# Dealing 32 ScalarE weight scalings over nine attention steps instead of five, in a cross attention and mixture-of-experts kernel

**Profile.** How to read it: one execution, slowest core, us unless ns; L and a number is a source line. 1 busy time by engine, 2 the same in 40 slices (tenths; PEclk the granted TensorE clock), 3 DMA queues, 4 the chain that set the end, 5 groups by cost and what they waited for, 6 DMA issues and landing times.

```text
span 236.9 us, 6269 instructions
## 1 busy us (share of the span) xinstructions
PE 220.4 (93%) x1855; PEld 210.1 (89%) x1855; DVE 183.3 (77%) x437; ACT 130.7 (55%) x361; POOL 146.0 (62%) x165
## 2 busy tenths in 40 slices
PE   7997999999799979799799999999999999999995
PEld 6795889999698969698699998988999999999994
DVE  3699979988989998999965866777666665766784
ACT  2414655774976587465587765444555555555430
POOL 6968445663489868997875365756663333697130
PEclk9999999999999999999999999999999999999999
DMA  3999999999930001001231032112333300001726
GB/s 116 299 158 348 391 283 319 385 378 380 381 113 14 25 11 34 25 11 45 60 87 43 23 91 70 58 34 68 94 103 90 83 21 26 22 23 30 260 71 202
DMA packets 25954, 31.25 MB, mean 132 GB/s; under 512 B 2572, under 2 KB 17328, under 8 KB 25794
## 3 DMA queue, kind: packets, MB, share of 16 engines
q1 hardware_dynamic: 20380, 24.63, 34.1%
q0 software_dynamic: 2432, 4.77, 6.7%
q10 hardware_dynamic: 3110, 1.47, 2.1%
HBM read 16.26 MB, written 14.85 MB: 131 GB/s over the span
## 4 chain that ended last, share of the span: by engine, by line
PE 56%; DVE 21%; issue 7%; ACT 5%; POOL 4%; DMA 3%; DVEq 2%; ACTq 0%; POOLq 0%; SPq 0%
PE bank L1146 23%; PE bank L1165 11%; PE bank L1018 8%; PE bank L1065 6%; DVE qk L1298 4%; DVE pv L365 3%; PE bank L1073 2%; ACT w_sb L773 2%; DMA pv<-expert_out 2%; PE bank L1130 1%; PE bank L1027 1%; DVE g_tile L1516 1%; PE bank L996 1%; DMA expert_out<-yo,xs 1%; DVEq L1513 1%
## 5 line engine op out<-in xcount | busy, mean ns | idle before, releaser
L689 POOL DMA_INDIRECT expert_out<-yo,xs x36 | 36.6, 1017 | 34.9 <-DVE yo L1534 16.5
L365 POOL TENSOR_TENSOR pv<-probs,ctx_sb 128x1408 f32<-128x1408 f32 x14 | 40.1, 2866 | 21.1 <-DVE probs L1349 21.1
L629 POOL DMA_INDIRECT routed<-rows,pos x32 | 35.7, 1115 | 16.8 <-DMA routed<-rows,pos 7.6
L1146 PE MATMUL bank<-xsT,g_tile 128*128 128x128 f32 x312 | 42.0, 278 | 1.3 <-DVE g_tile L1516 1.3
L1165 PE MATMUL bank<-w_sb,hid 128*128 x312 | 41.5, 276 | 0.1
L1146 PE MATMUL bank<-xsT,v_tile 128*128 128x128 f32 x312 | 41.2, 275 | 0.0
L1146 PEld LDWEIGHTS bank<-xsT,g_tile 128*128 128x128 f32 x312 | 37.9, 192 | 2.9 <-DVE g_tile L1516 2.5
L1516 DVE TENSOR_TENSOR g_tile<-g_sb,g_scale 128x512 f32 x39 | 27.0, 695 | 16.7 <-issue 9.8
L1165 PEld LDWEIGHTS bank<-w_sb,hid 128*128 128x128 f32 x312 | 38.0, 192 | 0.4 <-issue 0.4
L1298 DVE TENSOR_TENSOR qk<-bank,ctx_ig 128x2048 f32<-128x2048 f32 x16 | 36.5, 2284 | 2.1 <-ACT ctx_ig L715 1.5
L1146 PEld LDWEIGHTS bank<-xsT,v_tile 128*128 128x128 f32 x312 | 38.0, 192 | 0.0
(11 more groups left out here) (197 smaller groups left out, 323.4 us busy)
## 6 DMA issues: line engine op xcount, KB each, us to landing
routed<-pad_rows SPq DMA_DIRECT2D x4, 2080.0 KB, 20.2
xs<-routed SPq DMA_DIRECT2D x39, 65.0 KB, 2.0
g_sb<-in_L_ffn_w_dram SPq DMA_DIRECT2D x1, 2048.0 KB, 12.8
g_scale<-in_L_ffn_s_dram SPq DMA_DIRECT2D x1, 2048.0 KB, 17.4
v_sb<-in_L_ffn_wv_dram SPq DMA_DIRECT2D x1, 2048.0 KB, 28.6
pv<-expert_out SPq DMA_DIRECT2D x3, 512.0 KB, 4.8
x_sb<-in_x_dram SPq DMA_DIRECT2D x4, 256.0 KB, 5.6
ctx_sb<-in_ctx_dram SPq DMA_DIRECT2D x4, 256.0 KB, 6.0
```

Source lines behind the costliest of these rows:

```text
L365: return eng.tensor_tensor(pv[:, b, g0:g1, :, :], probs[:, b, :, g0:g1].rearrange("p h g -> p g h").unsqueeze(3).to_broadcast([P, many, H, ...
L629: pool.indirect_dma_start(out=routed[:, :], out_offset=bass.IndirectOffsetOnAxis(ap=pos[:, m % TOP, m // TOP:m // TOP + 1], axis=0), in_=r ...
L689: pool.indirect_dma_start(out=expert_out[:, :], out_offset=bass.IndirectOffsetOnAxis(ap=xs_i[:, t % XB, P:P + 1], axis=0), in_=yo[:, t % X ...
L1146: mm = nc.tensor.matmul(psum[:, n * P:n * P + P], weights[:, c % 2, n * P:n * P + P], xsT[:, c % 2, :], start=True, stop=True)
```

**Old kernel.**

| | before |
|---|---|
| median of 3 runs | 239.88 us (239.87 to 240.32) |
| profiled execution, its own time | 238.62 us |
| its span | 236.9 us |
| PE busy | 220.4 us, 93% |
| DVE busy | 183.3 us, 77% |
| ACT busy | 130.7 us, 55% |
| POOL busy | 146.0 us, 62% |
| the 32 scalings (ACT, line 773) | 391 to 416 ns each, first at 41.8 us, last at 92.6 us |
| chain that ended last | PE 56%, DVE 21%, issue 7%, ACT 5% (line 773: 2%), POOL 4% |

**Computes.**

```python
x = x + xattn(layernorm(x), ctx, ctx, Wq, bq, Wk, bk, Wv, bv, Wo, bo)   # scores: 16 x 16 heads of each token
h = layernorm(x)
gate, idx = top_k(softmax(h @ router_w), 2)
v   = h @ (wv[e] * sv[e])                   # e: the token's experts
y   = gelu(h @ (w[e] * s[e]))
out = (v * y) @ (w1[e] * s1[e])             # w1[e]: 512 x 128
x = x + sum over the two experts of gate * out
```

**Patch.** Before, the steps 3, 6, 7, 10 and 11 held 4, 8, 6, 8 and 6 scalings. After, the steps 3, 4, 5, 7, 8, 9, 11, 12 and 13 hold 4, 3, 3, 3, 2, 4, 3, 2 and 4 at the same place of the step, and the steps 7 and 11 two more at an earlier place, ahead of the copy of the scores (`scoresT`). The steps 6 and 10 hold none. The 32 operations are the same.

```diff
--- before.py
+++ after.py
@@ -298,8 +298,9 @@
             sem(n) for n in ("cleared", "tokens_set", "token_step", "whose_ready", "kept_psum"))
 
         POOL_SET, EPS_SET = 17, 8
-        SHARES = {3: 4, 6: 8, 7: 6, 10: 8, 11: 6}
-        assert sum(SHARES.values()) == E * FC
+        SHARES = {3: 4, 4: 3, 5: 3, 7: 3, 8: 2, 9: 4, 11: 3, 12: 2, 13: 4}
+        MORE = {7: 2, 11: 2}
+        assert sum(SHARES.values()) + sum(MORE.values()) == E * FC
         AHEAD = 2
         POOL_KEYS = 11
         NORM, LOGITS, PLACES = 6, 7, 8
@@ -727,6 +728,8 @@
                         residual(a[0])
                         second_mean(a[0])
                         second_squares(a[0])
+                    if g * G + j in MORE:
+                        value_scales(MORE, g * G + j, sum(SHARES.values()))
                     if a := group_at(g, j, LOGITS):
                         normed(a[0], G // 2)
                     if a := tile_at(g, j, 0):
@@ -752,7 +755,7 @@
                             act.wait_ge(s_psum, t - (G - 1))
                         nc.scalar.copy(xnT[:, quarter_of(j, -2), :], bank[0][:, 0:P]).then_inc(xnT_ready, 1)
                     if g * G + j in SHARES:
-                        value_scales(g * G + j)
+                        value_scales(SHARES, g * G + j)
                     if a := group_at(g, j, NORM):
                         normed(a[0], 0, G // 2)
                     if a := tile_at(g, j, 2):
@@ -762,13 +765,13 @@
                     if a := group_at(g, j, PLACES):
                         gates_in(a[0])
 
-                def value_scales(now):
+                def value_scales(shares, now, first=0):
 
                     if now == min(SHARES):
                         act.wait_ge(ld_w1, 16)
                         act.wait_ge(sv_ready, 1)
-                    first = sum(SHARES[n] for n in SHARES if n < now)
-                    for c in range(first, first + SHARES[now]):
+                    first += sum(shares[n] for n in shares if n < now)
+                    for c in range(first, first + shares[now]):
                         chunk = w1_sb[:, c * P:c * P + P]
                         nc.scalar.activation(chunk, chunk, ACT.Copy, scale=sv_col[:, c:c + 1]).then_inc(w1_scaled, 1)
 
```

**After the run.** Slower: a run takes 0.59% more time than it did.

The change made the kernel slower. Ten runs after it have a median of 241.59 us (240.71 to 242.04), ten runs before it 240.06 us (239.48 to 240.60); the ratio is 1.0059 with a 95% interval of 1.004 to 1.0077, so about 1.5 us. When the same kernel was timed again later, beside new runs of the kernel before, the ratio was 1.0039 (1.0015 to 1.0064).

What follows compares the result with a forecast made beforehand. Two alternating attention chains, TensorE with ScalarE and VectorE with GpSimd, were taken to bound the kernel, GpSimd's absorbing the gains. Gained 1.0 + 1.0, absorbed 2.0, perhaps 0.1 us left: 239.8 us, range 238.8 to 240.2.

Steps and rivals of the forecast that it cites:

- The freed time on TensorE: Step 6, likewise 10: output projection about 1.6 us earlier without the lump; about 1.0 us left at the transposes of qk.
- Its absorption behind GpSimd in steps 12 and 13: Step 12 waits 2.39 us for GpSimd's shift; in step 13 VectorE, 0.3 us earlier, still ends its pv share behind GpSimd's.
- GpSimd's chain to that shift starts from VectorE's softmax of step 6, which the lump never held back: Step 8: ScalarE waits 1.16 us for GpSimd's shift before normalising and copying zT, so step 6's gain is absorbed.
- The sum: gained 1.0 + 1.0, absorbed 2.0, so about 0: Attention steps: both TensorE gains, 1.0 us each, are absorbed behind GpSimd; perhaps 0.1 us left, 239.8 us.
- The scalings fit into ScalarE's idle time: Steps 4, 5, 8, 9, 12, 13: scalings fall mostly into ScalarE's idle; three in step 4, about 0.97 us, just fit before zT.
- The range, 238.8 to 240.2 us: Whole kernel: range around the predicted 239.8 us; faster by over 0.2% 0.30, within 0.2% 0.60, slower 0.10.
- The strongest way to the other side: Step 13: VectorE reaches its pv before GpSimd, taking 0.81 instead of 3.01 us; up to 2 us kept, 237.9 us.

**Why the prediction was wrong.**

**The main cause.** The change made the kernel slower, 241.59 against 240.06 us and in a second comparison 240.69 against 239.77 us, and it costs time in two places. In step 8 an indirect write of GpSimd takes 1.56 instead of 1.15 us and delays the chain to the second layernorm by about 0.4 us, in both profiled executions of the changed kernel. In step 12 TensorE idles 2.27 instead of 1.48 us, and in both profiled executions its clock then falls to half for over 3 us, a slow stretch. By their mean granted clock (0.984 to 0.986, where a single slow stretch gives 0.990 to 0.993), 10 of 24 runs had such a second slow stretch; they are 1.0 to 1.1 us longer than the runs with one. With the scalings of steps 6 and 7 put back into their lumps and TensorE's idle filled with eight products that nobody reads, the kernel took 239.95 us against 239.77 us before, and among runs with the same number of slow stretches it was within 0.06 us of the kernel before.

**The freed time on TensorE: right, a little smaller.** The prediction said that without the lump of eight scalings TensorE would start its output projection about 1.6 us earlier and then wait for VectorE's product. In step 6 TensorE's idle of 1.59 us ahead of it is gone, and it waits 0.45 us for qk instead. Counted from the output product of step 0, that of step 6 comes 1.45 us earlier. Its next large piece, the transposes of qk, was to keep about 1.0 us and keeps 0.84 us; VectorE was to gain about 0.5 us and gains 0.63 us.

**Its absorption behind GpSimd in steps 12 and 13: right.** The distance from TensorE's output product of step 8 to that of step 12 is 25.94 us after and 25.97 us before. VectorE's share of the value product began 0.22 instead of 0.52 us behind GpSimd's and took 3.32 instead of 3.01 us; it ended 0.69 us behind GpSimd's end, as before (0.68 us). The Trainium skill, "SBUF — State Buffer", section "Who interferes with whom", says that a `tensor_tensor` with both inputs in SBUF contends with GpSimd's reads and that the order of issue decides who blocks. The trace agrees: the product that began behind GpSimd's took 3.32 us and ended behind it, and the same product takes 0.81 us where GpSimd's does not run.

**"GpSimd's chain to that shift starts from VectorE's softmax of step 6, which the lump never held back": the step failed.** The start of the chain was indeed unmoved, but its length was taken as fixed. VectorE comes to its next products about 0.6 us sooner, and the indirect write in the chain, which in the kernel before began 0.33 us ahead of VectorE's product, now begins 0.27 us behind it. It takes 1.55 to 1.57 us in the five traces of kernels that have the scalings of steps 6 and 7 dealt out or left out and 1.15 us in the three that have their lumps of 8 and 6. TensorE's step 0 to 8 takes 47.43 to 47.56 us in the five and 47.01 to 47.04 us in the three. That the dealing of these steps causes it is shown; that VectorE's value product is what stretches the write is read from the overlap, and was not isolated. The overlap is regular: in the trace before, the four indirect writes that began 0.5 to 2.2 us ahead of the end of such a product took 1.42 to 3.00 us and ended 0.85 to 0.95 us behind it, and the stretched write of step 8 ends 1.01 us behind the product beside it.

**"The sum: gained 1.0 + 1.0, absorbed 2.0, so about 0": the step failed too, by leaving a term out.** Absorbed time was counted as free, and TensorE's clock had no term. The time came back as a longer idle of TensorE at one place: 2.27 us ahead of the output product of step 12, of which 1.48 us had been there before. In the profiled execution the clock fell from 2.4 to 1.2 GHz behind it, and the distance from step 12 to step 13 grew from 6.19 to 7.72 us. With this idle filled and all else as after the change, none of ten runs had two slow stretches, and none of ten with lumps of 8 and 6 scalings back in steps 10 and 11 (idle 1.45 us). Without the scalings, however, the idle was 2.28 us and none of ten runs had two either, so the idle goes with a higher chance of the fall and does not decide it alone. The Trainium skill, "TensorE: Matmul & The Clock Gate", section "Part 1: The HAM clock gate (the "warmup" mystery)", says that a monitor gates the clock by how busy TensorE has been, and that it does not start anew with the kernel, so that the moment of a change differs from run to run. The varying moment fits: with only the scalings of steps 10 and 11 dealt out the idle is the same 2.27 us, and 4 of 10 runs had two slow stretches, the profiled one not. That the clock follows how busy TensorE has been fits the fall behind the idle of step 12, but not every fall: in the changed kernel's trace it also fell at 14 us, with TensorE busy in full from 6 us on.

**The scalings fit into ScalarE's idle time: right where it was shown.** Step 4, the tightest, keeps its distance: zT starts 5.44 us after that of step 3, before (43.52 to 48.96 us) and after (44.55 to 49.99 us). Leaving out all 32 scalings gave no time back; that kernel took 241.60 us. That the other steps had room for theirs was not shown one by one.

**The range, 238.8 to 240.2 us: too narrow on the upper side.** It had no place for a clock that falls. The strongest way to the other side had been sought only in a gain.

**What stays open.** The first comparison gave 1.5 us, the second 0.9 us. The two causes give 0.4 us and, as a mean over the runs, 0.3 to 0.6 us (4 of 12 and 6 of 12 runs at 1.0 to 1.1 us). With the idle filled and the write of step 8 still stretched the ratio was 1.0014, and with both causes gone 1.0015, so the plain times do not resolve the 0.4 us; it rests on the traces and on the comparison within groups. With only the scalings of steps 10 and 11 dealt out the second slow stretch cost 0.65 us and not 1.0. The rest is that fewer runs of the changed kernel have no slow stretch: 2 of 24, against 17 of 54 of the kernel before. Single slow stretches are found in runs of every kernel; in the four traces that show one ahead of step 12 it lies at 14 to 26 us, ahead of anything the change touches. Whether this share is chance was not settled. The kernel without scalings took 241.60 us without a run of two slow stretches, and its runs with none are 1.6 us above those of the kernel before (241.06 against 239.46 us); why is open too.

**What to carry to other kernels.**

Moving work out of a critical engine's way gives nothing where another chain (here GpSimd's) sets the next meeting point, and the engine that arrives early turns the gain into one long idle (here 2.27 instead of 1.48 us): add the freed time to the idle that is already there, and ask whether TensorE's clock survives it. Filling such an idle with products that nobody reads is a cheap test; here it took the ratio to the kernel before from 1.0059 to 1.0014. An engine that arrives earlier can also slow a neighbour: look at what its operations will now overlap with. When runs of the same kernel differ by a microsecond, sort them by their mean granted clock before comparing, since one slow stretch (about 1 us) hides a difference of 0.4 us; the groups have to be large enough, and those of five to ten runs here did not all agree.

**What the runs showed of the hardware.**

In the kernel after, the granted clock fell about one microsecond after TensorE had resumed in step 12, not during the idle: it was 1.00 from 99 to 102 us, 0.50 from 103 to 105 us. Whether it falls depends on more than the idle. Both traces with the late slow stretch have another, early one at 14 to 17 us; two traces with the same idle but the early one at 22 to 26 us (only the scalings of steps 10 and 11 dealt out, and no scalings at all) held the clock. The first of these two, in stretches of 2 us (busy us of PE, PEld, DVE, ACT and POOL, then the granted clock):

```profile
20.00:22.00 2.00, 0.72 (x3) 0.44 (x3) 2.00 (x2) 0.58 (x3) 2.00 (x2) 1.00 1.08 416
22.00:24.00 2.00, 1.83 (x9) 1.86 (x10) 1.97 (x8) 0.42 (x1) 0.96 (x1) 0.57 1.11 430
24.00:26.00 2.00, 2.00 (x11) 1.80 (x9) 1.93 (x5) 0.24 (x1) 0.73 (x1) 0.57 0.98 413
...
100.00:102.00 2.00, 0.26 (x2) 0.26 (x3) 1.97 (x4) 1.33 (x4) 1.92 (x3) 1.00 0.00 0
102.00:104.00 2.00, 2.00 (x20) 2.00 (x20) 2.00 (x1) 1.34 (x7) 1.83 (x2) 1.00 0.00 0
```

Its early fall follows a thin stretch of TensorE, 0.72 us busy out of 2. But a thin stretch was neither enough nor needed. The kernel before had the same one and kept its clock:

```profile
20.00:22.00 2.00, 0.72 (x3) 0.43 (x3) 2.00 (x2) 0.59 (x3) 2.00 (x2) 1.00 1.08 404
22.00:24.00 2.00, 1.83 (x17) 1.86 (x18) 1.97 (x8) 0.42 (x1) 0.96 (x1) 1.00 1.10 424
```

And in the kernel after, the early fall came while TensorE was busy in full, from 6 us on:

```profile
10.00:12.00 2.00, 2.00 (x15) 1.54 (x13) 1.91 (x8) 1.18 (x4) 2.00 (x5) 1.00 1.19 296
12.00:14.00 2.00, 2.00 (x18) 2.00 (x19) 2.00 (x2) 0.00 (x0) 1.92 (x5) 0.93 1.10 322
14.00:16.00 2.00, 2.00 (x11) 2.00 (x10) 2.00 (x6) 0.00 (x0) 0.75 (x3) 0.50 0.22 27
```

What brings a fall about is therefore known only in part. One slow stretch is worth 1.0 to 1.1 us of the whole in the kernel before (239.46 against 240.47 us, 239.23 against 240.30 us), 0.9 to 1.5 us in the others, and 37 of the 54 runs of the kernel before that were timed beside the experiments had one.

An indirect write of GpSimd was longer when it began beside VectorE's value product, and ended only behind that product. The longest one in the kernel before took 3.00 us and ended 0.85 us behind it:

```profile
103.59 2.29 DVE L365 TENSOR_TENSOR pv<-probs,ctx_sb 128x2048 f32<-128x2048 f32 x1
103.73 3.00 POOL L629 DMA_INDIRECT routed<-rows,pos  x1 [0.30 <-issue]
```

The writes beside VectorE's qk product, which reads one of its inputs from PSUM, took 0.97 us (from 90.48 and 96.24 us). This is read from the overlap; no run took VectorE's product away.
